# Attention with relative bias: each head of a pair on its own 64 partitions

## What was changed

Head 0 of a pair has partitions 0 to 58 and head 1 partitions 64 to 122 of one joint tile of queries and keys: 2 shift rows, 9 constant rows, 48 score rows. Score matmuls take the 64-partition side of their head. The constant bias rows are in the maximum pass too, so the bias table for DVE holds zeros outside the band. The band matmuls have two slots per head (two of the three parts, then the third and zeros) of 64 rows each, 16 matmuls per exponent unit where there were 8. The exponent unit is issued in another order over two ticks and begins one tick later. Control rows are made by matmuls (pairs 0, 1) or by GpSimd (later pairs) instead of ScalarE.

```diff
-MAX_ROWS = 2 * QK_ROWS
-EXP_ROWS = CONST_ROW + 2 * CONSTS
+SIDE = 64
+CTRL = SHIFTS + CONSTS
+ROWS = CTRL + QK_ROWS
-SHIFT_LAG, LOADED_LAG, EXP_LAG = 2, 3, 6
-FIRST_EXPS = (11, 13, 15, 17, 20, 22, 24, 27)
+SHIFT_LAG, LOADED_LAG, EXP_LAG = 2, 3, 7
+FIRST_EXPS = (11, 13, 15, 17, 21, 23, 25, 29)
-        q_stack = sb("q_stack", [P, HEADS, LEN], BF16)
-        k_stack = sb("k_stack", [P, PAIRS, LEN], BF16)
+        stack = sb("stack", [P, 2, PAIRS, LEN], BF16)
+        q_stack, k_stack = stack[:, 0, :, :], stack[:, 1, :, :]
...
             def load_band(first, end):
                 for part in range(PARTS):
-                    sp.dma_start(band_tab[CHUNK * part:CHUNK * (part + 1), first:end, :], bass.AP(
...
+                    for a in range(2):
+                        row = SIDE * a + CHUNK * (part % BAND_SLOTS)
+                        sp.dma_start(band_tab[row:row + CHUNK, part // BAND_SLOTS, first:end, :], bass.AP(
...
-            def load_k_stack(p):
-            def load_q_stacks(p):
+            def load_stacks(p):
+                sp.wait_ge(k_ctrl_ready, p - FIRST_PAIRS + 1)
                 for a in range(2):
+                    sp.dma_start(stack[SIDE * a + CTRL:SIDE * a + ROWS, :, p, :], image[2 * p + a]
+                                 ).then_inc(stacks_loaded[p], 16)
...
             def max_scores(n):
+                side = slice(SIDE * a, SIDE * a + ROWS)
                 for c in range(CHUNKS):
                     first = qb * P + c * CHUNK
                     mm = pe.matmul(ps_max[n % 2][c * CHUNK:(c + 1) * CHUNK, :],
-                                   q_stack[0:MAX_ROWS, 2 * p + a, first:first + CHUNK], k_stack[0:MAX_ROWS, p, :],
-                                   start=True, stop=True)
+                                   q_stack[side, p, first:first + CHUNK], k_stack[side, p, :], start=True, stop=True)
...
             def exp_scores(e, a):
+                side = slice(SIDE * a, SIDE * a + ROWS)
                 for c in range(CHUNKS):
                     first = kb * P + c * CHUNK
-                    pe.matmul(ps_exp[e % 2][c * CHUNK:(c + 1) * CHUNK, a, :], k_stack[0:EXP_ROWS, p, first:first + CHUNK],
-                              q_stack[0:EXP_ROWS, 2 * p + a, :], start=True, stop=False)
+                    pe.matmul(ps_exp[e % 2][c * CHUNK:(c + 1) * CHUNK, a, :], k_stack[side, p, first:first + CHUNK],
+                              q_stack[side, p, :], start=True, stop=False)
+            def exp_band(e, a, slot):
+                side = slice(SIDE * a, SIDE * (a + 1))
                 for c in range(CHUNKS):
...
                     mm = pe.matmul(ps_exp[e % 2][c * CHUNK:(c + 1) * CHUNK, a, kb * P:kb * P + width],
-                                   bits(slice(0, PARTS * CHUNK), BC_CHUNK, CHUNK), band, start=False, stop=True)
+                                   bits(side, BC_CHUNK, CHUNK), band, start=False, stop=slot == BAND_SLOTS - 1)
...
                 e = exp_unit_at(t)
-                if exp_unit_at(t - 1) is not None:
-                    exp_scores(exp_unit_at(t - 1), 1)
                 if e is not None:
                     exp_scores(e, 0)
+                    exp_scores(e, 1)
+                    exp_band(e, 0, 0)
+                e = exp_unit_at(t - 1)
+                if e is not None:
+                    exp_band(e, 0, 1)
+                    exp_band(e, 1, 0)
+                    exp_band(e, 1, 1).then_inc(exp_scored, 1)
...
             for t in range(TICKS):
-                if t % TILES == 0 and t < MAX_TICKS:
-                    p = t // TILES
-                    nc.scalar.activation(k_stack[MAX_ROWS:EXP_ROWS, p, :], bits(slice(MAX_ROWS, EXP_ROWS), BC_KEYS, LEN),
-                                         ACT.Copy, scale=k_scale[MAX_ROWS:EXP_ROWS, p:p + 1]).then_inc(k_const_ready, 1)
...
+            def fill_control(p):
+                nc.gpsimd.tensor_scalar(k_stack[:, p, :], bits(slice(0, P), BC_KEYS, LEN), k_scale[:, p:p + 1], None,
+                                        ALU.mult).then_inc(k_ctrl_ready, 1)
```

More of the change, by code:

```diff
@@ L156, in onehot_constants @@
         for row, _, _ in const_rows(a):
-            table[0, BAND_LINE + a * EXP_ROWS + row] = 1.0
-            table[BUCKETS - 1, BAND_LINE + a * EXP_ROWS + row] = -1.0
+            table[0, BAND_LINE + a * P + row] = 1.0
+            table[BUCKETS - 1, BAND_LINE + a * P + row] = -1.0
     return table
@@ L173, in bit_constants @@
     bits = np.zeros((P, BC_COLS), np.uint16)
-    for r in range(PARTS * CHUNK):
+    for r in range(P):
         bits[r, BC_CHUNK + r % CHUNK] = BF16_ONE
@@ L201, in selections @@
         for s in range(SLOTS):
-            row = QK_ROWS * a + d * SLOTS + s
+            row = SIDE * a + CTRL + d * SLOTS + s
             keys[ch, K_PART[s], p, row] = BF16_ONE
-            queries[ch, Q_PART[s], p, a, row] = BF16_ONE
+            queries[ch, Q_PART[s], p, row] = BF16_ONE
     return bits
@@ L503, in _ @@
             sp.wait_ge(band_stored, 16)
[L504 to L508, removed]
+            load_band(0, FIRST_PAIRS)
+            for t in (1, 0):
+                sp.wait_ge(next_image_written[t], 16 * PARTS)
+            load_stacks(FIRST_PAIRS)
             load_tab(FIRST_PAIRS)
-            load_k_stack(FIRST_PAIRS + 1)
-            load_q_stacks(FIRST_PAIRS + 1)
+            load_stacks(FIRST_PAIRS + 1)
             load_tab(FIRST_PAIRS + 1)
@@ L551, in select_k, with select_q, k_control, q_control @@
             def select_k(p, part, bank):
-                for c in range(MAX_ROWS // CHUNK):
-                    mm = pe.matmul(bank[c * CHUNK:(c + 1) * CHUNK, :], selection(SEL_K + (part * FIRST_PAIRS + p) * MAX_ROWS, c),
-                                   parts[:, 1, part, :], start=part == 0, stop=part == PARTS - 1)
-                return mm
[L557 to L561, removed]
+                for c in range(CHUNKS):
+                    mm = pe.matmul(bank[c * CHUNK:(c + 1) * CHUNK, :], selection(SEL_K + (part * FIRST_PAIRS + p) * P, c),
+                                   parts[:, 1, part, :], start=part == 0, stop=part == PARTS - 1 and c % 2 == 1)
+                return mm
+            def select_q(p, part, bank, cols):
+                for c in range(CHUNKS):
+                    mm = pe.matmul(bank[c * CHUNK:(c + 1) * CHUNK, cols], selection(SEL_Q + (part * FIRST_PAIRS + p) * P, c),
+                                   parts[:, 0, part, cols], start=part == 0, stop=part == PARTS - 1 and c % 2 == 1)
+                return mm
+            def k_control(p, bank):
+                pe.wait_ge(k_diag_ready, p + 1)
+                for a in range(2):
+                    mm = pe.matmul(bank[SIDE * a:SIDE * a + CHUNK, :], k_diag[:, p, SIDE * a:SIDE * a + CHUNK],
+                                   bits(slice(0, P), BC_KEYS, LEN), start=False, stop=True)
+                return mm
+            def q_control(bank, cols):
+                for a in range(2):
+                    mm = pe.matmul(bank[SIDE * a:SIDE * a + CHUNK, cols], bits(slice(0, P), BC_IDENT + SIDE * a, CHUNK),
+                                   bits(slice(0, P), BC_QUERIES + cols.start, cols.stop - cols.start),
+                                   start=False, stop=True)
                 return mm
@@ L641, in exp_scores @@
-                    band = bass.AP(band_tab, first, [[HEADS * BAND, PARTS * CHUNK], [-1, width]])
+                    last = BAND - 1 - (P - CHUNK - c * CHUNK)
+                    band = bass.AP(band_tab, SIDE * a * BAND_SLOTS * PAIRS * BAND + (slot * PAIRS + p) * BAND + last,
+                                   [[BAND_SLOTS * PAIRS * BAND, SIDE], [-1, width]])
                     mm = pe.matmul(ps_exp[e % 2][c * CHUNK:(c + 1) * CHUNK, a, kb * P:kb * P + width],
-                                   bits(slice(0, PARTS * CHUNK), BC_CHUNK, CHUNK), band, start=False, stop=True)
@@ L689, in _ @@
                       start=True, stop=True).then_inc(line_projected, 1)
-            pe.matmul(ps_exp[0][:, 1, 0:HEADS], onehot_sb[:, BAND_LINE - 1:BAND_LINE].broadcast_to([BUCKETS, P]),
-                      rb_sb[:, :], start=True, stop=True).then_inc(near_projected, 1)
+            for a in range(2):
+                mm = pe.matmul(ps_exp[0][:, 1, 0:PAIRS], onehot_sb[:, BAND_LINE + a * P:BAND_LINE + (a + 1) * P],
+                               rb_sb[:, a::2], start=a == 0, stop=a == 1)
+            mm.then_inc(const_projected, 1)
             keep_warm(ps_max[0][:, :], WARM_NORM)
@@ L1094, in _ @@
             dve.wait_ge(first_q_selected, 1)
[L1095 to L1097 removed]
+            nc.vector.tensor_copy(q_stack[:, 0, 0:P], first_q_bank[:, 0:P]).then_inc(first_q_stacked, 1)
             _, first, end = PIECES[-1]
@@ L1201, in _ @@
             nc.gpsimd.tensor_copy(bv_wide[:, :], col_sb[:, 2:3].to_broadcast([P, P])).then_inc(bias_ready, 1)
+            pool.wait_ge(const_copied, 1)
+            pool.wait_ge(fc_loaded, 16)
+            for less in range(PARTS - 1):
```

(14 more changed lines are left out.)

292 lines of the change are left out of this document (128 added, 164 removed).

## The program it belongs to

```python
# x: (8, 512, 128), 16 heads of 8 channels; one batch element per core
h = layernorm(x)
q, k, v = (h @ w.T + b for each of wq, wk, wv)          # split into 16 heads
scores = q @ k.T / sqrt(8)                              # 512 x 512 per head
bias = rel_bias[bucket(k_pos - q_pos)]                  # 32 buckets; last one from distance 113 on
out = softmax(scores + bias) @ v
x = x + out @ wo.T + bo
z = layernorm(x); z_prev = z shifted by one position, first row zero
xr, xk = (mu * z + (1 - mu) * z_prev for mu_r, mu_k)
x = x + sigmoid(xr @ W_r.T) * (square(relu(xk @ W_k.T)) @ W_v.T)
```

## The kernel as it stood

| | |
|---|---|
| median of 3 runs | 93.33 us |
| profiled execution: its span, slowest core | 91.4 us |
| spans of the 8 cores | 89.8 to 91.4 us, granted clock 0.992 to 1.000 |
| PE / weight loads | 83.2 us (91%) / 47.9 us (52%) busy |
| DVE | 69.7 us (76%) busy |
| ScalarE | 59.1 us (65%) busy |
| GpSimd | 28.6 us (31%) busy |
| exponentials, L849, 32 | 32.5 us busy, mean 1024 ns |

### Profiler output for the unedited kernel

The page is one execution under the profiler, slowest core; times in us unless marked ns, Lnnn a source line. Parts: engine busy times, 40 slices in busy tenths (PEclk is TensorE's granted clock), DMA queues, the critical chain, the costliest instruction groups (busy, mean ns, idle before and its releaser), DMA issues.

```text
span 91.4 us, 3015 instructions; the slowest of 8 cores (89.8 to 91.4 us)
## 1 busy us (share of the span) xinstructions
PE 83.2 (91%) x1224; PEld 47.9 (52%) x1224; DVE 69.7 (76%) x212; ACT 59.1 (65%) x92; POOL 28.6 (31%) x60
## 2 busy tenths in 40 slices
PE   5989899999999899999998999998999999999900
PEld 2233644445635334487534676444684798647800
DVE  4488098998599998989999989999656309884640
ACT  0476492466859998479895598976769940098500
POOL 7998968991071010045013110105100500000000
PEclk9999999999999999999999999999999999999999
DMA  2950855883699879540351460100100000000011
GB/s 52 188 116 10 79 153 121 56 171 78 51 157 318 164 166 227 91 81 22 89 46 27 91 45 8 25 11 5 25 11 0 7 0 0 0 0 0 7 57 61
DMA packets 8957, 6.44 MB, mean 70 GB/s; under 512 B 2829, under 2 KB 8846, under 8 KB 8942
## 3 DMA queue, kind: packets, MB, share of 16 engines
q1 hardware_dynamic: 8606, 6.03, 36.0%
q10 hardware_dynamic: 336, 0.20, 0.7%
HBM read 4.60 MB, written 1.48 MB: 67 GB/s over the span
## 4 chain that ended last, share of the span: by engine, by line
PE 58%; DVE 26%; DMA 4%; ACT 3%; issue 3%; POOL 0%; DVEq 0%; SPq 0%
DVE ps_max L1043 16%; PE ps_max L582 11%; PE ps_out L670 9%; PE ps_exp L635 8%; DMA rb_sb<-rel_bias 4%; PE ps_exp L642 3%; PE ps_max L543 3%; PE ps_exp L559 3%; ACT probs L849 2%; PE ps_max L809 2%; DVE maxes L1043 2%; PE ps_misc L670 2%; PE ps_out L762 2%; PE ps_max L679 2%; PE ps_exp L553 2%
## 5 line engine op out<-in xcount | busy, mean ns | idle before, releaser
L1043 DVE CUSTOM_DVE_ANT_0 ps_max<-ps_max,bias_tab 128x512 f32<-128x512 f32 x64 | 42.8, 712 | 3.3 <-PE ps_max L582 2.2
L849 ACT ACTIVATE probs<-ps_exp 128x1024 f32<-128x1024 f32 x32 | 32.5, 1024 | 9.5 <-PE ps_exp L642 9.2
L582 PE MATMUL ps_max<-k_stack,q_stack 96*32 96x512 bf16 x256 | 27.4, 384 | 1.3 <-DVE maxes L1043 1.0
L635 PE MATMUL ps_exp<-q_stack,k_stack 116*32 116x512 bf16 x256 | 26.7, 381 | 0.3 <-ACT probs L849 0.3
L642 PE MATMUL ps_exp<-band_tab,bc_bits 96*32 96x128 bf16 (+4 forms) x256 | 19.5, 240 | 0.0
L670 PE MATMUL ps_out<-probs,v_sb 128*32 128x256 f32 (+1 forms) x200 | 18.5, 404 | 0.0
L582 PEld LDWEIGHTS ps_max<-k_stack,q_stack 96*32 96x32 bf16 x256 | 7.7, 93 | 13.8 <-DVE maxes L1043 8.8
L642 PEld LDWEIGHTS ps_exp<-band_tab,bc_bits 96*32 96x32 bf16 x256 | 9.5, 97 | 3.4
L635 PEld LDWEIGHTS ps_exp<-q_stack,k_stack 116*32 116x32 bf16 x256 | 9.3, 95 | 3.5 <-ACT probs L849 1.3
L1244 POOL CAST shift_parts<-maxes 128x8 bf16<-128x8 f32 x8 | 1.5, 189 | 26.7 <-issue 16.1
L1043 DVE DVE_READ_ACCUMULATOR2_ANT maxes<- 128x1 f32 x64 | 9.0, 141 | 0.0
(11 more groups left out here) (143 smaller groups left out, 114.3 us busy)
## 6 DMA issues: line engine op xcount, KB each, us to landing
bias_tab<-bias_line_dram SPq DMA_DIRECT2D x8, 128.0 KB, 5.2
k_stack<-k_image SPq DMA_DIRECT2D x6, 96.0 KB, 3.2
q_stack<-q_image SPq DMA_DIRECT2D x12, 48.0 KB, 2.0
band_tab<-band_line_dram SPq DMA_DIRECT2D x3, 180.0 KB, 5.0
q_stack<-qconst SPq DMA_DIRECT2D x2, 144.0 KB
w_sb<-weights SPq DMA_DIRECT2D x2, 128.0 KB, 3.3
y<-y_sb SPq DMA_DIRECT2D x2, 128.0 KB, 2.2
k_image<-parts SPq DMA_DIRECT2D x1, 192.0 KB, 5.0
```

What stands on the lines that cost most here:

```text
L582: mm = pe.matmul(ps_max[n % 2][c * CHUNK:(c + 1) * CHUNK, :], q_stack[0:MAX_ROWS, 2 * p + a, first:first + CHUNK], k_stack[0:MAX_ROWS, p, ...
L635: pe.matmul(ps_exp[e % 2][c * CHUNK:(c + 1) * CHUNK, a, :], k_stack[0:EXP_ROWS, p, first:first + CHUNK], q_stack[0:EXP_ROWS, 2 * p + a, :] ...
L849: nc.scalar.activation(probs[g % 2][:, p % 2, :, kb, :], ps_exp[e % 2][:, :, :], ACT.Exp).then_inc(exped, 1)
L1043: nc.vector.tensor_tensor_reduce(ps_max[n % 2][:, :], ps_max[n % 2][:, :], window, 1.0, -3.0e38, ALU.add, ALU.max, maxes[p % 2][:, a, qb:q ...
```

## Measured

The edit cost 4.0% of the run time.

The changed kernel takes 98.50 us (median of 4 runs, 97.28 to 100.41); the kernel before on the same chips takes 93.59 us (4 runs, 93.04 to 94.02). The ratio is 1.0402, 95% interval 1.0309 to 1.0495: slower. The profiled execution took 100.41 us, its spans are 93.7 to 98.6 us.

A forecast was written before the change was run, and what follows sets the result against it. TensorE bounds the steady part at 1.53 us per two ticks, DVE the floor right under it at 1.30. Gains of 2.5 (steady part) and 0.3 (setup), less 0.5 (late supply): 93.3 - 2.3 = 91.0 us, range 87.0 to 96.5.

The forecast's parts named there:

- TensorE needs 1.53 us for two ticks before and 1.31 after; 2.5 us are gained.: Steady part, tick 11 to last maximum: row halves at once shorten TensorE's two ticks; 5 us at most, 2.5 counted.
- The other half of the step: Steady part: DVE, when nothing holds it, starts a maximum every 0.65 us, 1.30 us for two, the floor under TensorE.
- The halves overlap; two changes of shape cost 0.11 us each.: Steady part: rows 0-63 and 64-127 work at once, 1.09 us with PV; two shape changes at 0.11 make 1.31 us.
- The strongest other side: the halves don't overlap, 103 us.: Steady part: doubled bands and shape changes add 0.22 us each over 26 tick pairs, about 103 us; slower by over 1%: 0.27.
- The setup gains 0.3 us.: Setup: three of nine query/key selection groups at 0.22 us go, control matmuls come; 0.3 us gained.
- The tail gains nothing.: After the last maximum: ScalarE's 1.02 us exponentials and one more tick of lag; no gain.
- Late supply costs 0.5 us.: Later stacks and shifts: band split behind constants on GpSimd and six band loads for three delay them; 0.5 us given back.

## Afterwards

### Why the prediction was wrong

The forecast was 91.0 us with a range of 87.0 to 96.5; the kernel takes 98.5 us against 93.6. Direction and range both missed.

**The main cause** of the slowdown, as far as the runs show it, is late supply ahead of the steady part, paid a second time by the clock behind it. The four control fills that the change puts on GpSimd behind the first pair's shift (6.18 us) and the two operations behind them hold the split of the second pair's shift until 31.97 us, when its maxima have been done since about 30.1. TensorE's next work is that shift's transpose: on six cores it stands still for 1.7 us (the other two wait for the same transpose or a bias table), and then all eight show a granted clock of 0.5, that is 1.2 GHz, for 6.8 us. Pairs 2 and 3 take 14.8 instead of 11.7 us, 3.1 of the 5.1 us by which the last maximum starts later. That the block alone makes the stall was shown in the kernel before: with four such operations added and nothing else, it took 95.79 us instead of 93.17 (ratio 1.0282, interval 1.0199 to 1.0365), with the same 1.7 us stall, though the clock then fell on two cores only, for 3.4 us. That the stall makes the clock fall was shown in the changed kernel: with filler matmuls in the stall no core's mean clock was below 0.975, and the last maximum started 1.1 us sooner. The rest of the 5.1 us is 1.8 us in the first pair, 0.4 us back in the second, and 0.7 us before the first maximum, which other executions of the same setup code don't all show. The tail after the last maximum gave 0.7 us back.

It is not the only thing in the way, though. With the fills later in the changed kernel, the last maximum came 1.8 us sooner, but the time was 98.53 us (ratio 1.0636): on four cores the next bias table came late in the DMA queue, because the band's store in front of it waits for GpSimd. With the band's store moved behind other transfers as well it was 97.64 us (ratio 1.0455, against 1.0402 for the change as it stands). Single waits for band tables and shift rows were left on three cores, and the clock fell to half on seven, four of which had no wait over 0.4 us ahead of it. In each of these kernels some core was held up, and the slowest of eight counts. So the runs show what the stall of the second pair's shift costs, but no run shows the kernel's time coming back; that these other gaps and clock falls make up the difference is read from the traces.

Step by step:

- *TensorE needs 1.53 us for two ticks before and 1.31 after; 2.5 us are gained.* This is the step that failed first: pairs 4 to 7 take 24.6 us in both kernels, so nothing was gained there. TensorE's size after was good: with DVE's maximum halved, so that TensorE alone sets the ticks, the new order took 1.32 us over a pair of heads without further work. The size before was not: by the same experiment the old order took 1.39 us, not 1.53, as part of its band matmuls already ran beside their neighbours. Over the last 23 maxima the two orders differ by 0.08 us a pair of ticks, not by 0.22. The other half of the step is DVE, which the forecast put at 1.30 us for two ticks, with room for TensorE to gain. In pairs 4 to 7 DVE was busy 23.7 of the 24.6 us before and 23.95 after. Halving its maximum sped up the last 23 maxima by 1.9 us in the new order and by 1.1 in the old one; at full size they take 18.72 us in the new order and 18.80 in the old.
- *The halves overlap; two changes of shape cost 0.11 us each.* Nearly right. With all 128 rows in the same order the two ticks took 1.71 us, with 64 rows 1.43. The changes of shape measured 0.11 us on the maximum group (0.33 against 0.22) and 0.14 on P times V (0.57 against 0.43). The Trainium skill, page "TensorEngine Tiling (Array Packing)", section "Key Properties", says that changing the tiling mode drains TensorE and that different tiles can work in parallel. The trace agrees with both, by the 0.11 and 0.14 us and by the 1.43 us against 1.71. The overlap is real, but the change itself had doubled the bands and added the two shape changes, and it had to earn these back first.
- *The strongest other side: the halves don't overlap, 103 us.* This rival fell: the halves overlap (1.43 us for two ticks against 1.71 with full rows), and even with full rows the kernel took 100.44 us. Its own terms also give more than it says: 26 times 0.44 us on 93.3 are 104.7, not 103. The slowdown came from elsewhere.
- *The setup gains 0.3 us.* Wrong in sign: the first pair lost 1.8 us. Each of its maximum groups stands among 128-row selection matmuls, so every tick changes shape both ways: 0.33 us for the group and 0.55 for a group of eight selections instead of 0.22 and 0.43. With full rows 1.1 of the 1.8 us were gone. The prediction had counted shape changes in the steady part and forgotten them here, where they are densest.
- *The tail gains nothing.* It gained 0.7 us: from the last maximum's start to the end it is 25.7 us instead of 26.4.
- *Late supply costs 0.5 us.* The mechanism was half named (the band's split behind the constants on GpSimd, and more loads in the DMA queue, but not the block of fills), and its size was 3.1 us in pairs 2 and 3. The fills' length could not be read from the old trace directly, but there was a row for it: GpSimd's six copies of 128 by 768 took 4.66 us. And in the old kernel the second pair's shift was split at 27.35 us as soon as its maxima were done, so any block that ends after that moves TensorE. What a stall does to the clock was not in the sum at all; the kernel before had hardly any such gap (clock 0.992 to 1.000).

What stays open is where the new order would be if nothing came late on any core. Single cores say slightly behind the old one. With fillers and moved loads one core takes 90.5 us, its first maximum at 14.6 us, and one without a long wait takes 92.3 us, its first maximum at 16.3. In the kernel before it is 89.8 us for the two that start at 14.8, and 90.9 and 91.0 for the two that start at 15.6. No changed kernel had all eight cores there. The source of the gaps that the profile puts down to nothing was not found, nor why the clock falls on some cores without a gap.

### What to carry to other kernels

Price a small helper moved to another engine by where it stands in that engine's order: ask which handshake waits behind it, and add the clock that a gap in TensorE's work costs afterwards. Before counting what side-by-side tiles save, measure what the old order already hides (shorten the other engine's work and look at the ticks), see how much of the stretch that other engine is busy, and count every change of tile shape, in the setup as well. And when eight cores run the same program, look at each core: a fix that frees four of them moves nothing if the other four meet the next late transfer.

### What the runs showed of the hardware

- A stall of 1.7 us on TensorE, with 64-row work around it, was followed by 6.8 us at 1.2 GHz on every core that had it; the same stall among 96-row matmuls brought the clock down on two cores of eight, for 3.4 us. With eight 128-row filler matmuls in the stall four cores stayed at 0.999 or 1.000 on average and no core was below 0.975.
- The clock also fell without a stall, behind stretches in which TensorE's matmuls ran side by side and its busy share was 0.8 instead of 0.9 to 1.0. A core with nearly the same shares (3.23 of 4 us against 3.27) kept 2.4 GHz, so the share alone doesn't decide it. That the lower share comes from the overlap is an inference. With fillers there and two weight loads moved, six cores kept 1.00 in 26 to 38 us; the other two fell behind gaps of 1.2 and 1.8 us.
- Three `tensor_tensor` operations of DVE with both inputs in SBUF (128 by 256) took 1.17 to 2.06 us on the eight cores where they took 0.95 or 0.96 before. On core 0, with 1.67 us, GpSimd was casting and subtracting the band then. The Trainium skill, page "SBUF — State Buffer", section "Who interferes with whom", says that a DVE instruction with two SBUF inputs contends with a GpSimd instruction that reads SBUF. The trace agrees in direction; no run isolated it.
- A change between 128-row and 64-row tiles made the group behind it longer by 0.11 us (0.22 alone) or 0.14 us (0.43 alone).
